# Stacks laid out in DRAM, nine equal attention steps, whole-array searches, and normalisation on VectorE alone

### What is the reference?

```python
xn = layernorm(x)
# attention: 16 heads of 16 features, causal
q, k, v = split(xn @ w_qkv)                      # 4096 x 768
scores = einsum('bqhd,bkhd->bhqk', q / 4, k)     # 1024 x 1024 per head, 64 heads
attn = softmax(where(causal, scores, -1e10))
s = einsum('bhqk,bkhd->bqhd', attn, v) @ w_out
# feed-forward: 6 blocks 256 -> 1024 -> 256
y = xn
for i in range(6):
    y = gelu(y @ W1[i].T + B1[i]) @ W2[i].T + B2[i] + y
    if i < 5:
        y = layernorm(y) * LN_G[i] + LN_B[i]
out = x + s * silu(y)
```

### What was edited?

The q and k parts of each group are laid out in DRAM, by DRAM-to-DRAM transfers during `mlp`, as the stacks of 50 rows that attention reads; values are stored with their columns of ones. A group then takes four stack transfers, and no copy on GpSimd. The order of the attention steps changes: nine steps of two exponentials each, where there were eight of two and two of one. In `mlp` the search matmuls use all 128 rows, with q stacks that are zero on the other head's rows. Scale and shift of the layer norm in `mlp` run on VectorE in two passes over four tiles of 256 columns, where ScalarE had one pass and GpSimd two.

```diff
-LOADS = 12
-NM_LOADS = 2
+LOADS = 4
+STORES = 2 * PARTS * 16
+def lay_out_stacks(sp, scratch, ones, n, laid):
+    bt, hg = divmod(n, HG)
+    for to, src, order in ((scratch["sq"], scratch["q"], (0, 0, 1)), (scratch["sk"], scratch["k"], (0, 1, 0))):
+        for side in range(2):
+            first = HG * HD * hg + PAIR * HD * side
+            for r, part in enumerate(order):
+                rows = src[first:first + PAIR * HD, part, SEQ * bt:SEQ * (bt + 1)].rearrange("(c d) n -> d c n", d=HD)
+                sp.dma_start(to[n, SIDE * side + r * HD:SIDE * side + (r + 1) * HD, :, :], rows).then_inc(laid, 16)
...
+def load_stacks(sp, scratch, to_q, to_k, n, loaded):
+    for to, src in ((to_q, scratch["sq"]), (to_k, scratch["sk"])):
+        for side in range(2):
+            rows = slice(SIDE * side, SIDE * side + ROWS)
+            sp.dma_start(to[rows, :, :].bitcast(F32), src[n, rows, :, :]).then_inc(loaded, 16)
 def load_values(sp, scratch, keep, n):
-    sp.dma_start(keep["v_raw"][n % 2][:], rows).then_inc(keep["v_loaded"][n % 2], 16)
+    sp.dma_start(keep["va"][n % 2][:], scratch["v"][n].rearrange("p t (h d) -> p t h d", h=HG)).then_inc(keep["v_loaded"][n % 2], 16)
-def augment(nc, pool, keep, n):
...
 # MaxSearch.pe_visit; whole is True in mlp, False in attend
+    def of_side(s, m, side):
+        return s.apart[m % 2] if side and m < AHEAD else s.q[m % 2]
-                rows = slice(SIDE * side, SIDE * side + STACK)
-                i = s.nc.tensor.matmul(s_ps[:, side, c * keys:(c + 1) * keys], s.q[m % 2][rows, first + c, qt * P:(qt + 1) * P],
+                rows = slice(0, P) if whole else slice(SIDE * side, SIDE * side + STACK)
+                i = s.nc.tensor.matmul(s_ps[:, side, c * keys:(c + 1) * keys], s.of_side(m, side)[rows, first + c, qt * P:(qt + 1) * P],
...
 # project: values with their ones, four stores of 512-byte pieces a group of tokens
-                sp.dma_start(vd.rearrange("(g j p) d -> g p j d", p=P, j=TILES)[g], vout[g % 2][:]).then_inc(v_stored[g % 2], 16)
+                for hg in range(HG):
+                    values = vout[g % 2][:, :, HG * hg:HG * (hg + 1), :].rearrange("p j h d -> p j (h d)")
+                    sp.dma_start(vd[HG * bt + hg, :, first:first + TILES, :], values).then_inc(v_stored[g % 2], 16)
...
 # mlp, queue of transfers
+            for n in range(2):
+                lay_out_stacks(sp, scratch, keep["ones"], n, keep["laid"])
+            sp.wait_ge(keep["laid"], 2 * LAYING * 16)
+            sp.wait_ge(cleared, 6)
             for m in range(2):
                 search.load(sp, m)
             for t in range(SLOTS + 1):
...
+                if t + 2 < N_GROUPS:
+                    lay_out_stacks(sp, scratch, keep["ones"], t + 2, keep["laid"])
...
 # mlp, GpSimd
+            for stack in (*search.q, *search.apart, *search.k):
+                nc.gpsimd.memset(stack.bitcast(F32), 0.0).then_inc(cleared, 1)
-                    nc.gpsimd.tensor_tensor(xx, xx, lng[i % 2][:].broadcast_to([P, TILES, DIM]), ALU.mult).then_inc(scaled, 1)
-                    nc.gpsimd.tensor_tensor(xx, xx, lnb[i % 2][:].broadcast_to([P, TILES, DIM]), ALU.add).then_inc(x_ready, 1)
 # mlp, ScalarE
-                if k == 6 and 0 < t <= NORMED:
-                    normalise(t - 1)
 # mlp, VectorE
                 elif k == 5:
-                    nc.vector.scalar_tensor_tensor(shift[:], mv[:, :, 0], -1.0, rstd[:], ALU.mult, ALU.mult).then_inc(shift_ready, 1)
+                    for j in range(TILES):
+                        i = nc.vector.scalar_tensor_tensor(xx[:, j, :], xx[:, j, :], mv[:, j, 0:1], lng[par][:, 0, :], ALU.subtract, ALU.mult)
+                    i.then_inc(scaled, 1)
+                elif k == 6:
+                    for j in range(TILES):
+                        i = nc.vector.scalar_tensor_tensor(xx[:, j, :], xx[:, j, :], rstd[:, j:j + 1], lnb[par][:, 0, :], ALU.mult, ALU.add)
+                    i.then_inc(x_ready, 1)
...
 # attention steps, as (half, key tile, first query, end, column in the step's buffer)
+    return [[part(0)], [part(1), part(3, BANK - P)], [far(0)], [part(2), part(6, BANK // 2)],
+            [far(1)], [far(2)], [far(3)], [part(4)], [part(5), part(7, BANK - P)]]
-                if step == 6 and n and n + 1 < N_GROUPS:
-                    pool.wait_ge(av_done, NS * n)
-                    augment(nc, pool, keep, n + 1)
```

More of the change, by code:

```diff
@@ L140, in load, with pe_visit @@
             sp.wait_ge(s.done, s.at[m - 2, NP - 1] + 1)
-        load_stacks(sp, s.scratch, s.q[m % 2], s.k[m % 2], m, s.loaded[m % 2])
+        for side in range(2):
+            rows = slice(SIDE * side, SIDE * side + STACK)
+            sp.dma_start(s.of_side(m, side)[rows, :, :].bitcast(F32), s.scratch["sq"][m, rows, :, :]).then_inc(s.loaded[m % 2], 16)
+            sp.dma_start(s.k[m % 2][rows, :, :].bitcast(F32), s.scratch["sk"][m, rows, :, :]).then_inc(s.loaded[m % 2], 16)
     def store(s, sp, m):
         sp.wait_ge(s.maxed, 2 * s.at[m, NP] + 2)
-        sp.dma_start(s.scratch["nm"][m].rearrange("a h (t q) -> (a h t) q", q=P), s.nmt[:]).then_inc(s.stored, 16)
-    def pe_visit(s, pe, s_ps, v):
+        for part in range(PARTS):
+            for side in range(2):
+                first = part * HG * QT + side * PAIR * QT
+                row = SIDE * side + STACK + part
+                to = s.scratch["sq"][m, row:row + 1, :, :].rearrange("a c (t q) -> a (c t) q", q=P)
+                sp.dma_start(to, s.nmt[first:first + PAIR * QT, :]).then_inc(s.stored, 16)
+    def pe_visit(s, pe, s_ps, v, whole):
         m, p = s.visits[v]
@@ L230, in project @@
         b = Bufs(nc, ctx)
-        xin = [b.sb(f"p_xin{u}", [P, TILES, DIM]) for u in range(2)]
         w_raw = b.sb("p_w_raw", [P, HALVES, 3 * DIM])
@@ L237, in project @@
                  for n in ("mq", "mk") for v in range(2)] for u in range(2)]
-        vout = [b.sb(f"p_vout{u}", [P, TILES, DIM]) for u in range(2)]
+        vout = [b.sb(f"p_vout{u}", [P, TILES, HEADS, 2 * HD]) for u in range(2)]
         stats = [b.sb(f"p_stats{u}", [P, TILES, 6]) for u in range(2)]
@@ L247, in project @@
         w_loaded, w_high, w_split = b.sem("p_w_loaded"), b.sem("p_w_high"), b.sem("p_w_split")
-        x_loaded = [b.sem(f"p_x_loaded{u}") for u in range(2)]
+        x_loaded = [b.sem(f"p_x_loaded{g}") for g in range(GROUPS)]
+        ones_ready = b.sem("p_ones_ready")
         stats_done, mean_done, var_ready = b.sem("p_stats_done"), b.sem("p_mean_done"), b.sem("p_var_ready")
@@ L273, in _ @@
                 weight_piece(sp, keep, w1t, w2t, 0, g, piece_loaded)
+            for g in range(2, GROUPS):
+                load_x(g)
             for g in range(GROUPS):
-                if g + 2 < GROUPS:
-                    sp.wait_ge(normed, g + 1)
-                    load_x(g + 2)
                 for m in range(4):
@@ L526, in _ @@
                     for n in range(2):
+                        sp.wait_ge(search.stored, STORES * (n + 1))
                         load_stacks(sp, scratch, sq[n], sk[n], n, keep["qk_loaded"][n])
[L528 to L532, removed]
                         load_values(sp, scratch, keep, n)
             for n in range(2):
-                sp.wait_ge(keep["qk_loaded"][n], (LOADS + NM_LOADS) * 16)
-            sp.wait_ge(keep["ones_loaded"], 4 * 16)
+                sp.wait_ge(keep["qk_loaded"][n], LOADS * 16)
+                sp.wait_ge(keep["v_loaded"][n], 16)
         @block.gpsimd
         def _(pool):
+            for stack in (*search.q, *search.apart, *search.k):
+                nc.gpsimd.memset(stack.bitcast(F32), 0.0).then_inc(cleared, 1)
             for t in range(SLOTS):
@@ L566, in high @@
                 nc.scalar.activation(xth[t % 2][:], tr_ps[:], ACT.Copy).then_inc(xth_done, 1)
[L568 to L573, removed]
             high(0)
@@ L700, in _, with part, far @@
                 for v in AT.get(n, ()):
-                    search.pe_visit(pe, s_ps, v)
+                    search.pe_visit(pe, s_ps, v, True)
 def attention_steps():
[L707 to L715, removed]
+    def part(kt, col=0):
+        half = kt // HG
+        return half, kt, P * kt, BANK * (half + 1), col
+    def far(kt):
+        return 1, kt, BANK, 2 * BANK, 0
+    return [[part(0)], [part(1), part(3, BANK - P)], [far(0)], [part(2), part(6, BANK // 2)],
+            [far(1)], [far(2)], [far(3)], [part(4)], [part(5), part(7, BANK - P)]]
 STEPS = attention_steps()
 NS = len(STEPS)
[L720 to L723, removed]
-LAST_OF = [max(n for n, unit in enumerate(UNITS) if unit[0] == step) for step in range(NS)]
-LAST_STEP = [max(step for step in range(NS) if STEPS[step][0] == half) for half in range(2)]
-DIAGONALS = [[sum(hi - lo for _, lo, hi in parts[:i]) for i, (kt, _, _) in enumerate(parts) if kt // HG == half] for half, parts in STEPS]
+FOURS = 3
+NU = 2 * NS
+LAST_STEP = [FOURS, NS - 1]
+DIAGONALS = [[col for half, kt, lo, _, col in parts if P * kt == lo] for parts in STEPS]
 SELECTS = sum(len(d) for d in DIAGONALS)
```

(90 more changed lines are left out.)

56 lines of the change are left out of this document (26 added, 30 removed).

### What did one profiled run look like?

The page is one execution under the profiler, slowest core; times in us unless marked ns, Lnnn a source line. Parts: engine busy times, 40 slices in busy tenths (PEclk is TensorE's granted clock), DMA queues, the critical chain, the costliest instruction groups (busy, mean ns, idle before and its releaser), DMA issues. The chain is left out here.

```text
span 1848.7 us, 29436 instructions
## 1 busy us (share of the span) xinstructions
PE 1700.0 (92%) x11216; PEld 1323.2 (72%) x11216; DVE 1171.2 (63%) x2644; ACT 947.8 (51%) x1380; POOL 502.0 (27%) x364
## 2 busy tenths in 40 slices
PE   6889999999989999999999999999999978789847
PEld 5678888788878888788888888788884333333336
DVE  5546777677867777677776777655544644446236
ACT  2344444455444454445544455444446866678823
POOL 1002333332333333233332332320112222222213
PEclk9889999999999999999999999999998988889979
DMA  5782020030030110300300203142004887787413
GB/s 196 259 215 42 12 41 13 21 41 13 12 53 9 29 31 12 49 13 12 47 7 21 47 7 46 22 63 36 1 9 71 139 133 116 123 132 123 96 56 136
DMA packets 91856, 115.73 MB, mean 63 GB/s; under 512 B 27208, under 2 KB 69832, under 8 KB 91656
## 3 DMA queue, kind: packets, MB, share of 16 engines
q1 hardware_dynamic: 91720, 113.90, 31.1%
HBM read 83.65 MB, written 30.15 MB: 62 GB/s over the span
## 5 line engine op out<-in xcount | busy, mean ns | idle before, releaser
L584 ACT ACTIVATE m_hid<-m_h_ps,m_b1s 128x512 f32<-128x512 f32 x384 | 264.5, 689 | 664.3 <-PE m_h_ps L673 619.0
L636 DVE TENSOR_TENSOR m_hidl<-m_hid,m_hidh 128x512 fp32r<-128x512 f32 x384 | 346.3, 902 | 351.2 <-ACT m_hidh L587 350.4
L840 ACT ACTIVATE a_prob<-a_st_ps 128x1024 f32<-128x1024 f32 x288 | 276.7, 1025 | 84.9 <-PE a_st_ps L878 82.5
L673 PE MATMUL m_h_ps<-m_xth,shared 128*128 128x512 f32 x768 | 285.9, 413 | 11.7 <-issue 9.3
L686 PE MATMUL m_y_ps<-shared,m_hidh 128*128 128x256 f32 x1536 | 284.5, 283 | 0.0
L587 ACT ACTIVATE m_hidh<-m_h_ps,m_b1s 128x512 fp32r<-128x512 f32 x384 | 260.7, 679 | 0.0
L686 PEld LDWEIGHTS m_y_ps<-shared,m_hidh 128*128 128x128 f32 x1536 | 248.7, 190 | 14.9
L546 POOL TENSOR_TENSOR xres<-xres,m_b2s 128x1024 f32<-128x1024 f32 x48 | 132.8, 2766 | 402.0 <-DVE xres L603 402.0
L686 PE MATMUL m_y_ps<-w2h,m_hidh 128*128 128x256 f32 x768 | 217.2, 283 | 0.0
L686 PE MATMUL m_y_ps<-shared,m_hidl 128*128 128x256 f32 x768 | 215.8, 281 | 0.0
L686 PE MATMUL m_y_ps<-w2l,m_hidh 128*128 128x256 f32 x768 | 214.6, 279 | 0.0
(11 more groups left out here) (111 smaller groups left out, 2944.1 us busy)
## 6 DMA issues: line engine op xcount, KB each, us to landing
mq<-q_parts SPq DMA_DIRECT2D x96, 128.0 KB, 4.8
mk<-k_parts SPq DMA_DIRECT2D x96, 128.0 KB, 7.5
shared<-q_parts SPq DMA_DIRECT2D x96, 128.0 KB
shared<-k_parts SPq DMA_DIRECT2D x96, 128.0 KB
q_parts<-mq SPq DMA_DIRECT2D x16, 512.0 KB, 5.8
k_parts<-mk SPq DMA_DIRECT2D x16, 512.0 KB, 3.2
raw<-w1t SPq DMA_DIRECT2D x48, 128.0 KB, 2.3
raw<-w2t SPq DMA_DIRECT2D x48, 128.0 KB, 2.2
```

The costliest lines, as they stand in the source:

```text
L584: nc.scalar.activation(hid[n % 2][:], h_ps[n % 2][:], ACT.Gelu, bias=b1s[i % 2][:, k:k + 1])
L636: nc.vector.tensor_tensor(hidl[n % 4][:], hid[n % 2][:], hidh[n % 4][:].bitcast(F32), ALU.subtract).then_inc(low_done, 1)
L673: m = nc.tensor.matmul(h_ps[n % 2][:], w[i % 2][:, c, k * P:(k + 1) * P], x[t % 2][:, c, :], start=(c == 0 and w is w1h and x is xth), sto ...
L840: nc.scalar.activation(to, scores, ACT.Exp).then_inc(exp_done, 1)
```

### What were the times without the change?

| | |
|---|---|
| median of 3 runs | 1853.83 us (1852.13 to 1854.62) |
| profiled execution, its own time | 1850.46 us |
| its span in the trace | 1848.7 us |
| TensorE clock granted, mean | 0.961 of full |
| PE busy | 1700.0 us (92%) |
| VectorE (DVE) busy | 1171.2 us (63%) |
| ScalarE (ACT) busy | 947.8 us (51%) |
| GpSimd (POOL) busy | 502.0 us (27%) |
| feed-forward: first and last Gelu start | 125.2 and 1390.9 us |
| attention: first and last exponential start | 1399.9 and 1760.5 us |
| DMA | 91,856 packets, 115.73 MB; 27,208 packets under 512 B |

### Did it help?

Change in run time: -3.3%.

| | before | after |
|---|---|---|
| median, us | 1854.22 (1852.13 to 1855.02) | 1791.9 (1788.39 to 1795.63) |
| ratio of the times | | 0.9666, 95% interval 0.9642 to 0.9689 |
| profiled execution, its own time | 1850.46 | 1795.63 |
| span in the trace | 1848.7 | 1793.9 |

The account below looks back on a forecast made before the run. TensorE was taken to bound the feed-forward stage, while attention should run at ScalarE's pace. The sum -28 + 8 - 55 + 2 = -73 us, and somewhat more if the start costs less, gave 1778 us, range 1744 to 1814.

Parts of the forecast that it names:

- A search visit costs 0.61 us in 48 rows and 0.48 in whole-array matmuls; about 200 visits give 28 us.: Feed-forward stage: whole-array search matmuls, with narrower visits saving 0.1 to 0.25 us, give back some 28 us over about 200 visits.
- VectorE's eight passes are hidden behind TensorE, GpSimd stops slowing VectorE, and TensorE still sets the pace.: Feed-forward stage: VectorE gets an estimated 3 us of 27 per slot, GpSimd drops two of three long passes; PE sets the pace.
- The first loads wait for the layout: up to 8 us.: Start of the feed-forward stage: the first loads now wait for the layout, up to 8 us lost.
- Attention: 55 of the 85 idle us go, as the masks no longer wait behind the copy of the values.: Attention stage: removing GpSimd's copy of the values, their 256-byte pieces and most stack transfers saves 55 of ScalarE's 85 idle us.
- way to a slower kernel: Attention stays transfer-bound and TensorE waits 0.6 us in each of 48 feed-forward slots: near 1862 us; chance of slower 0.04.
- The projection loses 2 us, by stores of twice the bytes.: Projection: it stores twice the bytes of values, 2 us lost.

### Why was the prediction right in direction and range, and where its sum failed?

It forecast 1778 us (1744 to 1814) and the measured time is 1791.9: 62 us gained of 76. No single cause made the gain; four share it, each measured by a run. The two largest are the whole-array search matmuls, 22 us of time, and the input loaded ahead in the projection, 22 us at the end of that stage. The layer norm taken off GpSimd gives 16 us and the laid-out stacks in the attention stage 10. Two losses of about 11 us each stand against them: TensorE's wait at the start of the feed-forward stage, and the stores of the values.

That the total fell into the range owes something to luck. Attention gave 31 us less than forecast, the searches 6 less, and the two losses came out 12 larger, while some 16 us from the moved layer norm and 22 in the projection came from terms that were not in the sum.

- *A search visit costs 0.61 us in 48 rows and 0.48 in whole-array matmuls; about 200 visits give 28 us.* The mechanism was right, the size a little high. In the trace a visit takes 0.47 us after, and with the 48-row matmuls put back the kernel took 1812.9 us, 22 us more. The overhead is visible in the trace only in the matmuls around the visit. The Trainium skill, TensorEngine Tiling (Array Packing), Key Properties, says that changing the tiling mode drains TensorE; the late neighbours agree with it.
- *VectorE's eight passes are hidden behind TensorE, GpSimd stops slowing VectorE, and TensorE still sets the pace.* The premise was right: the passes took 3.3 us a slot (four in 1.67). The conclusion left out a term. TensorE did stand at each of the five block boundaries, 22.7 us in all before and 4.9 after, since VectorE's cast of the last weights took 2.42 us beside GpSimd's pass and 0.29 without it. Behind the first of these stands, near 332 us, the granted clock was 0.50 for 4 us before and 1.00 after. With the old layer norm put back the kernel was 16 us slower and at that boundary a stand of 4.59 us was there again. The Trainium skill, SBUF — State Buffer, Who interferes with whom, says that a cast in a two-port mode contends with GpSimd for a pair of ports and that the later one is fully blocked; the cast of 2.42 us, which ended 0.14 us after the GpSimd pass of 2.67 us beside it, agrees with it.
- *The first loads wait for the layout: up to 8 us.* Somewhat undersized. VectorE waited 17.3 us for weights that were issued after the layout and the first search loads, and TensorE stood 11.2 us in one wait for VectorE, with the clock at 0.50 from 150 to 160 us.
- *Attention: 55 of the 85 idle us go, as the masks no longer wait behind the copy of the values.* This is the step that failed. The exponentials' span fell by 24 us, and with the old values (half the bytes, the copy on GpSimd) put back beside the 48-row searches it was the same, 337.4 against 339.2 us, though part of the mask waits was back. Without the copy TensorE waited 30.6 us for the k stacks. That the waits for the masks and for the values had been signs of late transfers all along fits this, but no run takes the copy alone. What holds the stage most is the store of the attention output, four transfers of 17 rows a group: cut into 16 rows and one, with the same bytes, they took 2.7 to 3.2 us to issue instead of up to 16, the exponentials' span fell by 41 us and the stretch behind it by 19, and the kernel ran in 1731.65 us, 58 us less. Bytes in the queue count too: with the search loads of four groups left out, 1.5 MB each, the kernel took 1763.88 us. So the change left most of the stage's gain where it was, in stores that it did not touch. The prediction had named this as half of its way to a slower kernel, a stage that stays bound by its transfers; the other half, TensorE waiting 0.6 us in each slot of the feed-forward stage, did not come: from 130 to 1330 us its waits without the 11.2 us at the start add up to 11 us, 0.2 a slot. How many of the transfer engines a 17-row store occupies no view here shows. The Trainium skill, DMA: Bandwidth & Descriptors, Why a DMA increments its semaphore by 16 and not by 1, says that the number of engines is the largest up to 16 that divides the slowest dimension of both sides. By that rule it would be one for 17 rows, 16 for 16, ten for 50 and 16 for 48. The 58 us agree with it for the stores; cutting the 50-row loads into 48 and 2 rows changed nothing (1789.65 us).
- *The projection loses 2 us, by stores of twice the bytes.* Wrong by its sign. The stores did cost 11 us (first transpose of the next stage at 96.0 us with the old values, 107.0 with the new). But the changed kernel loads all the input straight into its place, where the old one waited with two buffers: VectorE waited 22.9 us for input from 15 to 112 us before, not at all after, and the projection's last matmul group starts at 91.2 us instead of 112.5. With the stores of the values as before, so that only the loading of the input differed in this stage, the first transpose came at 96.0 us against 117.8 before: 22 us. That term was missing from the sum.

The parts measured apart do not add up exactly: 70 us of gains less 22 of losses leave 14 of the 62 us unassigned, or 9 if the nine equal attention steps gave their 5 us, which the runs cannot tell from none.

### What carries over to other kernels?

A wait that ends with a transfer names the last link, not the cause: look at how long the queue needs to issue each transfer, and at the one that takes 13 us, before crediting the engine that stood behind it. Row counts of transfers can matter as bytes do: here it paid 58 us to cut 17 rows into 16 and one, and nothing to cut 50 into 48 and two, so try each cut by itself. When a long pass leaves GpSimd, look for VectorE's casts that ran beside it and for what waited on them.

### What did the runs show of the hardware that was not expected?

- Four stores of 17 rows (68 KB each) took 1.2 to 15.9 us to issue, eight stores of 16 rows and one row 2.7 to 3.2 us. What stands behind in the same queue is issued later by as much.
- A cast of 128 x 256 from f32 to fp32r took 2.42 to 2.52 us before, beside a GpSimd pass over SBUF, and 0.29 us without one (18 casts into `w1h` in each kernel, from 300 to 1300 us); the 128 x 512 subtraction took 0.90 us on average with GpSimd's three passes a slot and 0.75 with one.
- Two 48-row matmuls side by side cost 0.61 us between whole-array ones, two 128-row matmuls in their place 0.47 us.
- After TensorE stood 4.46 us its granted clock was 0.50 for the next 4 us; after it stood 1.11 us at the same place in the changed kernel it stayed at 1.00.
